# Cross-attention of a perceiver kernel: all keys squared in place by VectorE and moved by transfers, instead of half of them turned by TensorE

## The edit

All four quarters of the keys now go the way of `p_d`: ScalarE writes the exponentials to `y_sq`, VectorE transposes them there in place, 16 transfers per pair of twice the size (128 KB for 64 KB) move them to `z_sq`, and ScalarE and GpSimd split them. There are 60 chunks of 1024 for 15 pairs; the last pair alone is turned by TensorE. The scores have three slots of two banks for four banks in two halves; `z_sq`, `dT_hi` and `dT_lo` have three slots for two; `y_sq` has two. The second context is loaded and split in steps 6 to 20 to tiles of its own, the loads behind the stage are placed earlier, and the weighing lags the scores by six steps.

```diff
-        LEAD = 4
-        LAG = 5
-        NE = 4 * NPR
+        LAG = 6
+        NCH = 4 * NPR
+        ND = NCH - 4
...
-            for pr in range(NPR):
-                sp.wait_ge(squared, 2 * pr + 2)
-                if pr >= 2:
-                    sp.wait_ge(d_lo, 2 * (pr - 1))
+            for pr in range(NPR - 1):
+                sp.wait_ge(squared, 4 * pr + 4)
...
+                if pr >= 3:
+                    sp.wait_ge(d_lo, 4 * (pr - 2))
                 for c in range(4):
                     for a in range(4):
-                        sp.dma_start(z_sq[32 * c:32 * c + 32, pr % 2, :, a, :],
-                                     y_sq[32 * a:32 * a + 32, pr % 2, :, GRP * c:GRP * c + GRP])\
-                            .then_inc(spread[pr % 2], 16)
+                        sp.dma_start(z_sq[pr % 3][32 * c:32 * c + 32, a, :, :],
+                                     y_sq[32 * a:32 * a + 32, pr % 2, c, :, :]).then_inc(spread[pr % 2], 16)
...
             def scores(hs, p):
-                if hs >= 1:
-                    pe.wait_ge(exped, 2 * (hs - 1) + p + 1)
+                b, h, q = hs // H, hs % H, 2 * hs + p
+                if q >= 3:
+                    pe.wait_ge(exped, q - 2)
...
             def exp_half(hs, p):
                 pr = hs // 2
                 act.wait_ge(maxed, hs + 1)
-                if p == 0 and hs >= 2:
-                    act.wait_ge(squared, hs - 1)
-                if p == 1 and pr >= 3 and hs % 2 == 0:
-                    act.wait_ge(turned, 4 * (pr - 2))
+                if p == 0 and hs % 2 == 0 and pr >= 2:
+                    act.wait_ge(spread[pr % 2], 256 * (pr // 2))
...
+            def square(hs, p):
+                dve.wait_ge(exped, 2 * hs + p + 1)
+                v.transpose(y_half(hs, p), y_half(hs, p)).then_inc(squared, 1)
...
+            for step in range(NHS):
+                w = step - LAG
+                scores(step, 0)
...
+                if w >= 0:
+                    weigh(2 * w)
+                scores(step, 1)
...
+                if w >= 2 and w % 2 == 0:
+                    project_v(w // 2 - 1)
+                if w >= 0:
+                    weigh(2 * w + 1)
```

More of the change, by code:

```diff
@@ L142, in build @@
         wo0_at = A.at
-        A.take("mask_place", (P, B * NBLK, S), U8)
+        ctxT1_hi = [A.take("ctxT1_hi0", (P, HALF), F32R)]
         stage = A.at
@@ L155, in build @@
         A = Arena(nc, probs_at, qk_at)
[L156 to L159, removed]
-        A = Arena(nc, qk_at, ctx_at)
[L161 to L168, removed]
+        raw_at = A.at
+        raw = A.take("raw", (P, CTX))
+        ctxT1_lo = Arena(nc, raw_at, A.at).take("ctxT1_lo", (P, CTX), F32R)
+        attn0T = Arena(nc, raw_at, A.at).take("attn0T", (P, B, H // 2, S))
+        y_at = A.at
+        y_sq = A.take("y_sq", (P, 2, 4, 2, GRP))
+        wo0 = Arena(nc, y_at, A.at).take("wo0_sb", (P, H // 2, D))
+        z_sq = [A.take("z_sq0", (P, 4, 2, GRP))]
+        ctxT1_hi.append(A.take("ctxT1_hi1", (P, HALF), F32R))
+        dT_lo2 = A.take("dT_lo2", (P, 1024), F32R)
+        A = Arena(nc, qk_at, ctx_at)
+        ctxT0_hi = A.take("ctxT0_hi", (P, CTX), F32R)
+        ctxT0_lo = A.take("ctxT0_lo", (P, CTX), F32R)
+        z_sq.append(A.take("z_sq1", (P, 4, 2, GRP)))
+        A = Arena(nc, qk_at, ctx_at)
+        ctx_raw1 = Arena(nc, A.at, ctx_at).take("ctx_raw1", (P, CTX))
+        ctx1_lo = A.take("ctx1_lo", (P, NBLK, D), F32R)
+        ctx1_hi = A.take("ctx1_hi", (P, NBLK, D), F32R)
         A = Arena(nc, ctx_at, end)
[L171 to L174, removed]
+        ctx0_hi = A.take("ctx0_hi", (P, NBLK, D), F32R)
+        ctx0_lo = A.take("ctx0_lo", (P, NBLK, D), F32R)
+        ctx_raw0 = Arena(nc, A.at, end).take("ctx_raw0", (P, CTX))
+        z_sq.append(A.take("z_sq2", (P, 4, 2, GRP)))
         dT_at = A.at
-        dT_hi = A.take("dT_hi", (P, 2, 1024), F32R)
-        dT_lo = A.take("dT_lo", (P, 2, 1024), F32R)
+        dT_hi = [A.take(f"dT_hi{i}", (P, 1024), F32R) for i in range(3)]
+        dT_lo = [A.take(f"dT_lo{i}", (P, 1024), F32R) for i in range(2)] + [dT_lo2]
         u_sb = A.take("u_sb", (P, 2 * S))
@@ L239, in build @@
         y_scaled = A.take("y_scaled", (P, 3, D))
[L241 to L246, removed]
+        half_at = qk_at + B * CTX * 4
+        k1_raw = Arena(nc, qk_at, half_at).take("k1_raw", (P, B * CTX))
+        cap = Arena(nc, qk_at, half_at).take("cap", (P, B * NBLK, S))
+        ctxT_raw2 = Arena(nc, half_at, ctx_at).take("ctxT_raw2", (P, B * CTX))
+        A = Arena(nc, half_at, ctx_at)
         xm = A.take("xm", (P, B, E0, S))
@@ L256, in build @@
         v1 = A.take("v1", (P, B * NBLK, H, DA + 1))
+        wkvo1 = A.take("wkvo1_sb", (P, 3, D))
         A = Arena(nc, ctx_at, end)
@@ L350, in qk_pair, with ctxT_part, ctx_blocks, ctx_part @@
             return t[:, 2 * n:2 * n + 2, :, :].rearrange("p h b s -> p (h b s)")
-        def ctxT_part(c):
+        def ctxT_part(b, c):
             cols = slice(c * 512, (c + 1) * 512)
[L355 to L365, removed]
+            if b == 0:
+                return ctxT0_hi[:, cols], ctxT0_lo[:, cols], raw[:, cols]
+            return ctxT1_hi[c // 2][:, c % 2 * 512:(c % 2 + 1) * 512], ctxT1_lo[:, cols], raw[:, cols]
+        def ctx_blocks(b):
+            return (ctx1_hi, ctx1_lo) if b else (ctx0_hi, ctx0_lo)
+        def ctx_part(b, g):
+            hi_t, lo_t = (t[:, 4 * g:4 * g + 4, :].rearrange("p k d -> p (k d)") for t in ctx_blocks(b))
+            return hi_t, lo_t, (ctx_raw1 if b else ctx_raw0)[:, 4 * g * D:4 * (g + 1) * D]
+        def slot(n):
+            at = 2 * (n % 3)
+            return ps[:, at:at + 2, :]
+        def turn_slot(m):
+            return slot(2 * NHS + m - ND)
+        def y_half(hs, p):
+            return y_sq[:, hs // 2 % 2, :, hs % 2, GRP // 2 * p:GRP // 2 * (p + 1)]
         def z_chunk(m):
-            return z_sq[:, m // 2 % 2, :, :, :].rearrange("p h a (d t i) -> p d t (h a) i", d=2, t=4)[:, m % 2]
+            return z_sq[m // 4 % 3][:].rearrange("p a h (d t i) -> p d t (a h) i", d=4, t=4)[:, m % 4]
         def d_ring(t, m):
-            return t[:, m % 2, :].rearrange("p (t g i) -> p t g i", t=4, g=8)
+            return t[m % 3][:].rearrange("p (t g i) -> p t g i", t=4, g=8)
+        def q_bank(i):
+            return ps[:, 6 + (0, 3, 6, 9)[i] % 2, :]
+        def qk_bank(n):
+            return ps[:, 6 + (1, 2, 4, 5, 7, 8, 10, 11)[n] % 2, :]
         def place_q(engine, b, j):
@@ L458, in _ @@
+            sp.wait_ge(spread[0], 256 * (NPR // 2))
+            get(wo0[:], "wo0", "o0")
+            sp.wait_ge(d_lo, ND - 4)
+            get(ctxT_raw2[:], "ctx_t", "ctxT2")
             sp.wait_ge(scored, 2 * NHS)
-            get(ctxT_raw2[:], "ctx_t", "ctxT2")
             get(w1[:], "w1", "w1")
             get(w2[:], "w2", "w2")
-            sp.wait_ge(turned, NE)
-            sp.wait_ge(d_lo, 2 * NPR)
+            get(mask_sb[:], "mask_t", "mask")
+            sp.wait_ge(pv_d, NCH - 1)
@@ L523, in _ @@
             keep_warm(0, WARM)
-            pe.wait_ge(load["x"], 32)
+            pe.wait_ge(load["ident"], 16)
             turn_xn(0)
             def make_q(i):
-                pe.wait_ge(load[f"wqk{min(i, 1)}"], 32)
+                if i:
+                    pe.wait_ge(load["wqk1"], 32)
+                    pe.wait_ge(qk_lo_done, 2 * i - 1)
+                else:
+                    pe.wait_ge(load["wq"], 16)
                 for t in range(2):
-                    last = mm(ps[:, 4, t * T:(t + 1) * T], wq0[:, (2 * i + t) * P:(2 * i + t + 1) * P], xnT[:],
+                    last = mm(q_bank(i)[:, t * T:(t + 1) * T], wq0[:, (2 * i + t) * P:(2 * i + t + 1) * P], xnT[:],
                               start=True, stop=True)
@@ L535, in make_qk @@
             def make_qk(n):
+                if n == 0:
+                    pe.wait_ge(load["wk"], 16)
                 pe.wait_ge(q0_sb, n // 2 + 1)
-                if n >= 2:
-                    pe.wait_ge(qk_lo_done, n - 1)
+                if n >= 2 and n % 2 == 0:
+                    pe.wait_ge(qk_lo_done, n)
                 for j in range(2):
-                    last = mm(ps[:, 6 + n % 2, j * T:(j + 1) * T], wk0_t[:, 2 * n + j, :],
+                    last = mm(qk_bank(n)[:, j * T:(j + 1) * T], wk0_t[:, 2 * n + j, :],
                               q0T[:, n // 2 % 2, n % 2, :], start=True, stop=True)
@@ L545, in scores @@
             def scores(hs, p):
[L547 to L550 removed]
+                b, h, q = hs // H, hs % H, 2 * hs + p
+                if q >= 3:
+                    pe.wait_ge(exped, q - 2)
+                if hs == H:
+                    pe.wait_ge(splitT_pool, 2 * p + 2)
+                for i in range(2):
+                    c = 2 * p + i
                     if hs == 0:
@@ L560, in scores @@
-                    last = mm(ps[:, c, :], qk_hi[:, h, b, :], ctxT_lo[:, cols], start=False, stop=True)
-                last.then_inc(scored, 1)
[L563 to L572, removed]
```

(257 more changed lines are left out.)

184 lines of the change are left out of this document (69 added, 115 removed).

## The program it belongs to

```python
q = x1 @ Wq                                        # x1: layer-normed latents (2, 128, 128)
k, v = jnp.split(x2 @ Wkv, 2, axis=-1)             # x2: context (2, 2048, 128)
q, k, v = map(_split_heads, (q, k, v))             # 16 heads of 64
attn = jax.nn.softmax(jnp.einsum('bhid,bhjd->bhij', q, k) * SCALE, axis=-1)
out = jnp.einsum('bhij,bhjd->bhid', attn, v)
return out.transpose(0, 2, 1, 3).reshape(b, l, h * d) @ Wo + bo
```

## Where the time went without the edit

| | before |
|---|---|
| median of the runs | 486.55 us |
| profiled execution / its span | 486.0 us / 484.3 us |
| TensorE busy over the span | 433.9 us (90%) |
| VectorE, ScalarE, GpSimd busy | 339.2, 273.8, 165.3 us |
| 130 to 160 us: TensorE, VectorE, ScalarE, GpSimd busy of 30 us | 30.0, 24.8, 21.5, 12.0 us |
| VectorE: one transposition of 1024 (L1360), one maximum of 1024 (L1364), one `eT_lo` of 512 (L1351) | 1245, 1222, 686 ns |
| ScalarE: one exponential of 1024 (L1019), one `dT_hi` of 1024, one `eT_hi` of 512 (L949) | 1116, 1065, 597 ns |
| first score; last step's turns begin; next stage's first product (L692) | 15.0, 230.1, 269.3 us |

### Profiler output for the unedited kernel

One profiled execution on the slowest core, in us unless ns is written; L12 is line 12 of the kernel. 1 busy time (PEld: TensorE's weight loads), 2 busy tenths in 40 slices (PEclk: granted clock), 3 DMA queues, 4 the chain that ended last, 5 costly groups with the idle time before them and its releaser, 6 DMA issues.

```text
span 484.3 us, 8752 instructions
## 1 busy us (share of the span) xinstructions
PE 433.9 (90%) x3422; PEld 361.0 (75%) x3422; DVE 339.2 (70%) x532; ACT 273.8 (57%) x429; POOL 165.3 (34%) x108
## 2 busy tenths in 40 slices
PE   5797999999899999999878788699969999986896
PEld 4575899999799999999878645466457888864685
DVE  3478778888877888887631384760679999964574
ACT  2356667767567776666740235431029999982344
POOL 0012532234334623332445047300006657430024
PEclk9799999999899999999998999799999999998899
DMA  7613244332233333334369300079993000010000
GB/s 252 237 39 89 50 119 140 83 77 72 53 73 83 87 78 83 77 77 120 76 191 418 126 0 2 0 156 212 204 259 141 3 1 3 3 30 1 1 0 12
DMA packets 27176, 45.17 MB, mean 93 GB/s; under 512 B 6016, under 2 KB 24192, under 8 KB 25344
## 3 DMA queue, kind: packets, MB, share of 16 engines
q1 hardware_dynamic: 27136, 44.62, 33.6%
HBM read 19.30 MB, written 0.13 MB: 40 GB/s over the span
## 4 chain that ended last, share of the span: by engine, by line
PE 56%; DVE 14%; SPq 8%; ACT 6%; DMA 6%; issue 6%; POOL 2%; POOLq 0%; ACTq 0%; DVEq 0%
SPq L484 6%; PE ps L558 6%; PE ps L560 5%; PE ps L580 5%; PE ps L559 5%; PE ps L581 5%; PE ps L582 5%; PE ps L574 5%; DMA kstack<-k_lo 3%; PE ps L920 3%; PE ps L826 3%; PE ps L847 3%; DVE w_ring L1512 3%; DVE max L1364 3%; SPq L446 2%
## 5 line engine op out<-in xcount | busy, mean ns | idle before, releaser
L1230 POOL TENSOR_TENSOR dT_lo<-z_sq,dT_hi 128x1024 fp32r<-128x1024 f32 x32 | 76.2, 2384 | 120.0 <-ACT dT_hi L949 120.0
L1364 DVE TENSOR_REDUCE max<-ps 128x1 f32<-128x1024 f32 x64 | 78.1, 1222 | 16.8 <-PE ps L560 13.8
L1512 DVE SCALAR_TENSOR_TENSOR w_ring<-ps,neg_nbias,cap 128x1024 f32<-128x1024 f32 x56 | 67.6, 1276 | 3.3 <-PE ps L826 3.3
L949 ACT ACTIVATE eT_hi<-ps 128x512 fp32r<-128x512 f32 x64 | 38.2, 597 | 53.5 <-PE ps L574 53.4
L1163 ACT ACTIVATE p_ring<-w_ring,nbias_sb 128x1024 f32<-128x1024 f32 x56 | 62.2, 1145 | 1.5 <-DVE w_ring L1512 0.8
L558 PE MATMUL ps<-ctxT_hi,qk_hi 128*128 128x512 f32 x128 | 53.7, 420 | 9.1 <-ACT p_d L1019 7.7
L1351 DVE TENSOR_TENSOR eT_lo<-ps,eT_hi 128x512 fp32r<-128x512 f32 x64 | 43.9, 686 | 20.0 <-ACT eT_hi L949 19.9
L1360 DVE STREAM_TRANSPOSE y_sq<-p_d 128x1024 f32<-128x1024 f32 x32 | 39.9, 1245 | 16.8 <-ACT p_d L1019 15.9
L560 PE MATMUL ps<-ctxT_lo,qk_hi 128*128 128x512 f32 x128 | 51.5, 403 | 0.0
L559 PE MATMUL ps<-ctxT_hi,qk_lo 128*128 128x512 f32 x128 | 51.5, 402 | 0.0
L1019 ACT ACTIVATE p_d<-ps,nmax 128x1024 f32<-128x1024 f32 x32 | 35.7, 1116 | 27.5 <-DVE nmax L1394 27.5
(11 more groups left out here) (217 smaller groups left out, 896.1 us busy)
## 6 DMA issues: line engine op xcount, KB each, us to landing
z_sq<-y_sq SPq DMA_DIRECT2D x256, 64.0 KB, 2.0
w_sb<-in_w SPq DMA_DIRECT2D x2, 2048.0 KB, 14.6
kstack<-k_hi SPq DMA_DIRECT2D x8, 512.0 KB, 10.0
kstack<-k_lo SPq DMA_DIRECT2D x8, 512.0 KB, 12.1
ctxT_raw<-in_ctx_t SPq DMA_DIRECT2D x2, 1024.0 KB, 7.1
ctx_raw<-in_ctx_nat SPq DMA_DIRECT2D x2, 1024.0 KB, 8.6
ctxT_raw<-in_ctx_t SPq DMA_DIRECT2D x1, 2048.0 KB, 8.2
wg_sb<-in_wg SPq DMA_DIRECT2D x1, 1088.0 KB, 13.9
```

What stands on the lines that cost most here:

```text
L949: return nc.scalar.activation(dst, src, ACT.Copy)
L1230: nc.gpsimd.tensor_tensor(d_ring(dT_lo, m), z_chunk(m), d_ring(dT_hi, m), ALU.subtract)\
L1364: return v.tensor_reduce(max2[:, p:p + 1], ps[:, 2 * p:2 * p + 2, :], AX.XY, ALU.max)
L1512: v.scalar_tensor_tensor(w_ring[:, (at - 1) % 3, :].rearrange("p (h n) -> p h n", h=4), ps[:, bank:bank + 2, :].rearrange("p a (h n) -> p ...
```

## A guess before measuring

TensorE's own work was taken to bound the kernel before, the transfers' loop the new step (6.15 us). Savings of 15 us in full steps, about 4 at the context change and 8 behind the last scores gave 459 us, range 446 to 476.

## Timing with the edit

New time over old: 0.942, so faster.

The changed kernel takes 458.97 us (457.68 to 459.43, 4 runs) against 486.39 us, a ratio of 0.942 (0.939 to 0.946): 27.4 us less. The profiled executions took 458.6 us after and 486.0 us before, and their timelines show where the difference lies. The table goes by the start of each step's first product of scores on TensorE; "next stage" is the first product of the stage behind (L738, before L692).

A forecast was written before the change was run, and what follows sets the result against it.

The forecast's parts named there:

- pace: Steps with both scores and weighing: 26 full steps save 0.57 us each, 15 us in all.
- end of the stage: Behind the last scores: of 39 us about 31 remain, 8 us less.
- Main cause: TensorE from 58 to 230 us: its own work sets the pace, 6.50 us a step, 0.88 us of it turns.
- The new pace: Changed loop: TensorE could do a step in about 5.85 us; transfers and two `y_sq` slots make it 6.15 us.
- 26 steps save 0.57 us each, 15 us: Full steps of the loop: each 0.57 us shorter at the new step of 6.15 us, 15 us together.
- The change of context: TensorE's stop where the context changes: it goes, about 4 us.
- The stretch behind the last scores: Waits of 10 us for the last pair's issues and 5.6 us for a weight load shrink, 8 us less.
- The way to the other side: Double-size transfers land later and hold the exponentials: 7.5 us a step, ending at 494 us; chance of slower 0.09.

## Looking back

### Why the prediction was right, and where its sum was not

The forecast was 459 us and the kernel takes 458.97 us, so direction, size and range are right. Part of the agreement is luck: two terms, pace and end of the stage, were put 8.7 us too large together (15 and 8 us for 11.7 and 2.6), and a gain of 9.7 us at the start was missing.

- **Main cause, right and shown.** The forecast said that TensorE's own work sets the pace of the kernel before, and that the turns are 0.88 us of a step. With that time put back on TensorE alone, the changed kernel takes 473.0 us for 459.0, and a step 6.72 us, as in the kernel before (6.73). So 13 to 14 of the 27.4 us are the turns that TensorE no longer makes.
- **The new pace, right.** The forecast was 5.85 us a step for TensorE alone and 6.15 us with the loop over the two slots of the exponentials, which the sixteen issues of a pair hold up. Measured were 5.87 and 6.18 us. From a pair's first exponential to the landing of its last transfer the forecast had 23.6 to 25.5 us; the fifteen pairs took 23.4 to 26.4 us, and in 12 of 14 cases the exponential that needs the slot began within 0.2 us of that landing. Leaving out four of sixteen transfers, with the row sums added by a one-input reduction in both kernels, brought 460.2 down to 452.9 us and the step from 6.21 to 5.87 us: the loop over the transfers holds the pace, as was said. With twice the bytes the issues stayed 0.64 us apart, and the landing grew from 2.0 to 2.4 us. The term "26 steps save 0.57 us each, 15 us" is 11.7 us in the trace: 24 steps saved 0.54 us each, 13.0 us, and the first step with weighing, in part at half the granted clock, lost 1.4 us.
- **The change of context, right.** Said 4 us, 3.8 us measured; 1.3 us of it fell in the step behind the stop, in which the granted clock was 0.50 for 3.4 us.
- **The stretch behind the last scores, too large.** The forecast took 8 us off, "of 39 us about 31 remain"; 35 remain, and counted from the start of the last step 2.6 us are saved. It took out waits without asking what stands behind them. The issues of the last pair are gone from the chain that ended last, and in their place stand eight low parts on GpSimd in a row, 18.8 us. Nor did it add up TensorE's work there: from 204 to 242 us TensorE is busy for 33.9 of 38 us, with twelve chunks to weigh at 1.43 us, four to turn at 0.88 us and the output products. So relieving GpSimd alone, with four of the eight low parts given to VectorE, changed nothing (459.4 us); the issues and the landing of the last moved pair then stood in the chain.
- **The start, missing.** The forecast had no term for it; 9.7 us were gained there. The context is loaded in four pieces, each with a wait of its own, and the first scores begin 2.5 us earlier. The first six steps take 33.2 us for 40.4; with the third slot's look-ahead taken away they take 44.5 us.
- **What the forecast did not see: the turns alone do not give it, and the third slot is a condition.** It credited the missing turns alone. Three quarters of the turns taken out of the kernel before saved only 8 us, since TensorE then waited for GpSimd's low part behind ScalarE's work. And the changed kernel without the third slot takes 499.9 us, some 13 us more than the kernel before, at 7.29 us a step, since in the new order of TensorE's work a weighing then stands in the chain from one head's exponentials to the next. Whether two slots would do with the old order, both halves of the scores in a row, was not run. The third slot lets TensorE write scores while two halves still wait for their exponentials.
- **The way to the other side** (later landing, 7.5 us a step, 494 us) did not come: the landing grew by 0.4 us only.

What of the 9.7 us at the start is the loads in pieces and what the slot was not separated further.

### What to carry to other kernels

When a stage is bound by one engine, add up that engine's work in every stretch of the stage, start and end too; what it sheds comes back only down to the next loop, here the reuse of a slot through sixteen issues one behind the other. Before moving work off the bounding engine, ask whether its buffers let it run ahead of the chain that feeds it. And issues can be dearer than bytes: here twice the bytes in as many transfers cost the issuing engine nothing.

### What the runs showed of the hardware that was not expected

An addition of 128 x 2 on VectorE with both inputs in SBUF took 0.15 us wherever GpSimd had nothing to do and 9.66 us once, ending within 0.02 us of the end of GpSimd's row of instructions; in the changed kernel's loop it took 0.97 us on average, and as a reduction with one input 0.12 us. Of its 16 additions there, the 14 that met an instruction of GpSimd all ended 0.01 to 0.02 us behind that instruction's end. Likewise four subtractions of 1024 on VectorE, all beside GpSimd's, ended 1.08 us behind GpSimd's each time, so dividing this two-input work between the two engines gave turns, not parallel work. The Trainium skill, page "SBUF — State Buffer", section "Who interferes with whom", says that a VectorE instruction with two SBUF inputs contends with a GpSimd instruction that reads SBUF. The traces agree, with up to 2.24 us in the changed kernel and 9.66 us once where four transfers were left out, beside 0.15. That once VectorE was held through several GpSimd instructions in a row (six, started at 137.80 to 148.38 us); in the changed kernel it got through behind the first each time, eight times although the next followed without a gap. Why it did not that once is open.

A float32 product of 256 columns of zeros shows as two records 0.22 us apart and costs 0.43 us; read by one record it is underpriced by half.
